# Where the transposes of the normed rows stand in TensorE's order in the Griffin bodies

**Profiler page.** The page is one execution under the profiler, slowest core; times in us unless marked ns, Lnnn a source line. Parts: engine busy times, 40 slices in busy tenths (PEclk is TensorE's granted clock), DMA queues, the critical chain, the costliest instruction groups (busy, mean ns, idle before and its releaser), DMA issues. The chain is left out here.

```text
span 839.4 us, 12644 instructions
## 1 busy us (share of the span) xinstructions
PE 727.0 (87%) x3204; PEld 536.3 (64%) x3205; DVE 457.4 (54%) x1259; ACT 363.6 (43%) x764; POOL 365.9 (44%) x538
## 2 busy tenths in 40 slices
PE   1769888989898899889956799999999999999993
PEld 1547666767675565455634577878888776566662
DVE  1834659676876764243324555575566555544432
ACT  1383757786776431113103456356546533111110
POOL 2123346676666755245444232442342133545452
PEclk9776989999999999999988899999999999999998
DMA  7476068776411113722213000000000010222221
GB/s 220 171 188 216 15 209 234 175 209 202 121 57 64 33 58 97 205 58 69 63 57 101 0 1 0 14 13 6 6 14 13 1 33 31 77 64 67 65 69 44
DMA packets 51647, 70.14 MB, mean 84 GB/s; under 512 B 11208, under 2 KB 39504, under 8 KB 51600
## 3 DMA queue, kind: packets, MB, share of 16 engines
q1 hardware_dynamic: 39184, 45.98, 19.0%
q0 software_dynamic: 7776, 21.49, 8.8%
q10 hardware_dynamic: 4640, 2.13, 1.0%
HBM read 42.71 MB, written 26.87 MB: 83 GB/s over the span
## 5 line engine op out<-in xcount | busy, mean ns | idle before, releaser
L1915 PE MATMUL b<-arena 128*128 128x256 f32 x384 | 86.7, 381 | 6.0 <-ACT arena L2043 6.0
L1609 PE MATMUL b<-down,shared 128*128 x336 | 83.1, 392 | 5.6 <-issue 2.7
L1620 ACT ACTIVATE shared<-b 128x512 f32<-128x512 f32 x42 | 25.1, 597 | 138.0 <-PE b L1582 138.0
L1582 PE MATMUL b<-gate,shared 128*128 x168 | 80.7, 603 | 2.8 <-ACT shared L1615 2.2
L1915 PEld LDWEIGHTS b<-arena 128*128 128x128 f32 x384 | 71.5, 190 | 17.4 <-ACT arena L2043 5.7
L1669 POOL DMA_INDIRECT shared<-slots_in,row_now_again x42 | 40.3, 961 | 92.2 <-DVE shared L1657 91.0
L1582 PE MATMUL b<-up,shared 128*128 x168 | 79.0, 593 | 0.0
L1609 PEld LDWEIGHTS b<-down,shared 128*128 128x128 f32 x336 | 62.2, 195 | 16.4 <-issue 9.3
L1081 DVE SCALAR_TENSOR_TENSOR b<-arena,b 128x256 f32<-128x256 f32 x144 | 59.8, 481 | 9.7 <-ACT b L878 9.5
L1663 POOL DMA_INDIRECT shared<-slots_in,row_now x46 | 45.6, 992 | 36.6 <-DVE row_now L1629 16.3
L1642 DVE TENSOR_TENSOR shared<-shared,b 128x512 f32<-128x512 f32 x42 | 28.8, 687 | 56.1 <-PE b L1582 50.0
(11 more groups left out here) (305 smaller groups left out, 1574.1 us busy)
## 6 DMA issues: line engine op xcount, KB each, us to landing
slots_in<-zeros SPq DMA_DIRECT2D x16, 1040.0 KB, 9.6
down<-csd SPq DMA_DIRECT2D x16, 512.0 KB, 4.7
gate<-in_L_ffn_gate_w_dram SPq DMA_DIRECT2D x1, 4096.0 KB, 14.5
up<-in_L_ffn_up_w_dram SPq DMA_DIRECT2D x1, 4096.0 KB, 16.8
down<-in_L_ffn_down_w_dram SPq DMA_DIRECT2D x1, 3072.0 KB, 15.3
x<-in_L_attn_a_u_dram ACTq DMA_DIRECT2D x4, 512.0 KB, 6.4
x<-x SPq DMA_DIRECT2D x8, 256.0 KB, 5.5
arena<-in_L_attn_b_up_W_dram SPq DMA_DIRECT2D x2, 768.0 KB
```

Of the source, the lines that this page charges most:

```text
L1582: last = pe.matmul(bank[:, :], xT[:, k, :], w[name][:, bass.ds(ex, 1), k, :].rearrange("p a f -> p (a f)"), start=(k == 0), stop=(k == KD ...
L1609: last = pe.matmul(b_y[:, 0:D], hT[:, k, :], w["down"][:, bass.ds(ex, 1), k, :].rearrange("p a f -> p (a f)"), start=(k == 0), stop=(k == ...
L1620: act.activation(sg[:, :], b_gate[:, :], ACT.Silu).then_inc(sg_done, 1)
L1915: last = pe.matmul(up_banks[f % 3][:, half * ST:(half + 1) * ST], w[name][:, k, f * P:(f + 1) * P], x1nT[:, k, :], start=(k == 0), stop=(k ...
```

**Old kernel.**

| | before |
|---|---|
| time, median of 3 runs | 840.92 us (840.48 to 844.81) |
| the profiled execution: its own time, its span | 841.44 us, 839.4 us |
| mean granted TensorE clock | 0.947 of full speed |
| busy over the span: PE, DVE, ACT, POOL | 87%, 54%, 43%, 44% |

**Computes.**

```python
x = x + _L0_attn_b_ref(_layernorm(x, axis=-1), ...)      # Griffin, x is [1, 2048, 256]

def _L0_attn_b_ref(x, ...):                              # D = H = 256, F = 768
    xn = rmsnorm(x, norm1_w)
    left = gelu(xn @ left_W + left_b)
    right = rg_lru(causal_depthwise_conv(xn @ right_W + right_b, conv_w, conv_b),
                   ga_W, ga_b, gx_W, gx_b, a_param)
    x1 = left * right @ out_W + out_b + x
    x1n = rmsnorm(x1, norm2_w)
    mlp = gelu(x1n @ up1_W + up1_b) * (x1n @ up2_W + up2_b) @ down_W + down_b
    return mlp + x1
```

**Patch.** In a body with a step behind, the transposes stand directly behind the down projection and the left projection of the next step follows them. The wait for ScalarE's copy is taken out of the helper and stands ahead of the up products. Without a step behind the order is as before. No instruction of work is added or taken away.

```diff
     def pe_x1T(pe, s):
         pe.wait_ge(S["x1n_done"], at(s, 2))
         pe_transposes(pe, b[5], x1n, S["x1nT_ps"])
-        pe.wait_ge(S["x1nT_done"], after(s + 1))
...
         pe_out(pe, s, q)
         if behind:
             pe_down(pe, s - 1)
+            pe_x1T(pe, s)
         if ahead:
             pe_left(pe, s + 1, 1 - q)
-        pe_x1T(pe, s)
+        if not behind:
+            pe_x1T(pe, s)
+        pe.wait_ge(S["x1nT_done"], after(s + 1))
         pe_up(pe, s, 0)
```

**After the run.** Run time went down by 0.53%.

| | before | after |
|---|---|---|
| time, median (lowest to highest), 7 runs each | 840.92 us (840.48 to 844.81) | 837.41 us (835.10 to 843.67) |
| ratio after to before, 95% interval | | 0.9947 [0.9927, 0.9968] |
| the profiled execution: its time, its span | 841.44 us, 839.4 us | 835.56 us, 833.6 us |
| mean granted TensorE clock of the span | 0.947 | 0.944 |

The account below looks back on a forecast made before the run. The prediction took TensorE to bound the Griffin bodies: 8.24 us of distances less six times 0.43 gave 5.7 us, less 0.1 per body 5.1 us net. It forecast 835.8 us, range 833.2 to 839.0.

Parts of the forecast that it names:

- the mechanism: Griffin bodies: the left projection, 1.73 us, runs under ScalarE's copy, so TensorE's wait for that copy goes wholly.
- the 5.1 forecast: Six Griffin bodies: net gain of 5.1 us, from 5.7 us less 0.1 us per body.
- the side of 0.5%: Whole kernel: chances 0.69 faster by over 0.5%, 0.27 within 0.5%, 0.04 slower by over 0.5%.
- TensorE sets the pace in these bodies: Griffin bodies: TensorE is busy 27.62 of 29.00 us; its waits for the copy are 5.3 us over seven.
- the gates, the scan and the output projection follow TensorE: Later chain, gates to output projection: follows TensorE's gates and moves with them, as does the kernel's end; no size given.
- The size, 5.7 us before any price: Six bodies: distances from transposes to up products, 8.24 us in all, less six times 0.43 us of transposes: 5.7 us.
- The price, 0.1 us per body: Ahead of the early transposes: x1n wanted 1.73 us sooner, with 0.22 to 0.33 us margin in steps 2 to 6.
- GpSimd's root: Griffin bodies, rival: the root comes late by 0.8 us a body and the gain is nil; no separate chance given.
- The left Gelu later: Griffin bodies: the left Gelu starts later but before ScalarE has the first up product; no size given.
- The strongest way to a slower kernel: Denser bodies draw clock 0.94 over five 29 us stretches: 8.7 us added, 844.5 us; slower by over 0.5% had chance 0.04.

Follow-up runs that it names:

- second comparison: The changed kernel run once more, nothing edited, against the kernel before run beside it: 835.23 us over 6 runs, ratio 0.9918 [0.9893, 0.9942].

**Why the prediction was right, and where its size was off.**

The prediction was 835.8 us with a range of 833.2 to 839.0; the kernel took 837.41 us. The direction, the mechanism and the range held. Two terms of 0.1 us per body were off: a price was taken off that was not paid, and a gain of the same size was left out. The gain by the traces was therefore 6.3 us and not the 5.1 forecast, while the first medians show 3.5. That the median came out 1.6 us from the forecast is in part luck, and so is the side of 0.5% on which the first ratio fell (0.53%; a second comparison gave 0.82%).

**The main cause.** The time fell because the left projection of the next step (1.73 us) now runs while ScalarE copies the transposed rows out of PSUM (0.60 us, and some 1.3 us from the transposes' start until the up products may start). With the early transposes kept and only the wait put back ahead of the left projection, the kernel took 843.30 us, 1.0007 [0.9988, 1.0026] times the kernel before: the gain comes of the overlap, and the early transposes by themselves give none. TensorE's waits for this copy fell from 5.3 us over seven to 0.7 over one. That a transpose on TensorE lands in PSUM and needs a copy behind it, by VectorE in its words, is also what the Trainium skill says, in "TensorE: Matmul & The Clock Gate", section "Part 4: PE-mode transpose"; the trace agrees on the copy, which is ScalarE's here and takes 0.60 us.

**TensorE sets the pace in these bodies, so what is taken out there is taken out of the time.** Right. The six bodies together went from 175.22 to 169.18 us, and TensorE's other two standing waits, for the scan's product and for the copy of xn, stayed at 2.8 and 2.0 us. That the gates, the scan and the output projection follow TensorE and move with it, was right too: with the new order in four bodies only, each of those took about 28 us, and the next, with the old order, 28.80, against 28.78 before.

**The size, 5.7 us before any price.** Too small by 0.6. I counted, for each body, the distance from transposes to up products less the 0.43 us of the transposes, which is 1.04 us for the body of step 1; it saved 1.15. The missing 0.1 us per body goes with the first weight load of the up products. In the body of step 5, before, it started with its matmul, at 621.03, since it stood behind the same wait; after, it starts 0.21 ahead of it (614.94 and 615.15), and the up products take 5.20 instead of 5.30 us to the next transposes. With the pause of TensorE filled by a useless matmul they still took 5.29, so it is not the idle array, and the held-back weight load is what remains; and with the wait put ahead of the left projection it was that projection which took 1.83 instead of 1.73. The Trainium skill ("TensorE: Matmul & The Clock Gate", section "Step-by-step: what each phase is for") says that TensorE pulls a weight load ahead of matmuls in flight when the two do not conflict in the array, or when the load goes to a background buffer; the trace agrees in the rows where no wait stands between, by 0.1 to 0.2 us.

**The price, 0.1 us per body because x1n would come just in time.** This term failed. By the table of the kernel before, x1n stood 0.22 to 0.33 us ahead of the place in the bodies of steps 2 to 6, and with 0.2 for the weight load something was left even so; the 0.1 was caution and did not follow from these figures. It was nil: in all six bodies the transposes start 5.17 or 5.18 us behind the down projection, exactly where the left projection started before. GpSimd's root, which could have come late, did not move: x1n is complete 4.85 us behind the down projection's start in the body of step 5, before and after. The margin was there but thin. These are the scaling, the weight load and the transposes in the body of step 2 of the changed kernel:

```profile
528.29 0.62 DVE L2173 TENSOR_SCALAR arena<-arena 128x256 f32<-128x256 f32 x2 [2.40 <-POOL arena L2283]
...
528.96 0.53 PEld L1865 LDWEIGHTS b<-ident,arena 128*128 128x128 f32 x4
...
529.14 0.60 PE L1865 MATMUL b<-ident,arena 128*128 128x128 f32 x4
```

x1n is complete at 528.91, the weight load follows 0.05 us behind it, and the transposes start at 529.14. With both terms put right the sum is 5.7 + 0.6 = 6.3 us. The traces show 6.04 and 175.22 - 168.89 = 6.33, and with the output projection of step 7 left out of each sum, since its clock varies, 6.26 and 6.22.

**The left Gelu later, but before the first up product.** The second half is right: in the body of step 5 it runs from 615.35 to 616.19 us, and the first up product's Gelu follows at 617.08. The first half is wrong: it starts 7.54 us behind the down projection's start (607.81), before it was 8.04 (612.84 to 620.88), since it stood behind the late copy then.

**The strongest way to a slower kernel, a lower clock in denser bodies.** It did not come: the granted clock of the changed kernel from 500 to 640 us is 1.00 with TensorE busy 136.61 of 140 us. With a useless matmul in each wait in the old order TensorE was busy 136.56 us, against 132.61 before, also at 1.00, and the kernel took 841.87 us, 0.9996 [0.9980, 1.0012] times that before.

**Why the first medians show 3.5 us and not 6.** Part of it is the lower clock around the output projection of step 7: that and the next down projection together took 8.54 us before, 9.99 in the first trace of the changed kernel and 8.70 in the second, so 1.5 and 0.2 us of the gain are given back there. The rest is scatter between executions, whose cause stays open. Some of it lies ahead of the Griffin bodies, where no instruction differs: the down projection of the body of step 1 started at 496.71 us before and at 496.04 and 496.77 in the two traces of the changed kernel. The same kernel before had a median of 840.92 us over 7 runs and of 842.82 over 25 others; the changed one 837.41 over 7 and 835.23 over 6. By the averages of the executions it gained 4.0 us in the first comparison and 7.2 in the second, and the traced 6.3 lie between. The intervals of the two ratios, 0.9947 [0.9927, 0.9968] and 0.9918 [0.9893, 0.9942], overlap; 6.3 of 842 us would be 0.9925, inside the second and just below the first. The slowest of the changed kernel's first seven, 843.67 us, had a mean granted clock of 0.937, the fastest, 835.10 us, one of 0.951; but one of 835.56 had 0.944, so the clock's mean alone does not order them.

**What to carry to other kernels.**

Behind a transpose whose result another engine must copy before the next product, look for work of TensorE that is ready and needs neither, and put it between; to hide the wait whole, transposes and filler together have to last as long as the copy's round trip (here 0.43 + 1.73 us against 1.3, from the transposes' start). Read from the timeline what the engine upstream has ready at the earlier place, for that margin (here 0.2 to 0.3 us to the transposes in five of the six bodies, and 0.05 to their weight load in the tightest) decides whether the wait vanishes or only changes its name. And take the gain from start-to-start distances and not from the wait's row: 5.3 us stood there for seven waits, and taking six of them away gave 6.0 to 6.3.

**What the runs showed of the hardware that I had not expected.**

A wait on TensorE cost 0.1 us beyond the pause, and with it the first weight load behind the wait did not run ahead: a left projection took 1.83 us behind a wait and 1.73 without, a set of up products 5.30 and 5.20, and filling the pause did not change that. And behind one and the same pause of 1.4 us the matmuls of the output projection of step 7 (x8 in the profile) took between 1.99 and 3.78 us in the traces of the kernel before, of the changed one and of its variants, that is, at full clock or wholly or mostly at half; between two kernels that moves the time by more than one of these bodies gains, so a difference of a microsecond needs the bodies read one by one.
